# The remaining fields' rows, summed by DMA gathers that add, in the stage OR

## The chip, the cores and the metric

One core of one Trainium2 chip. The metric is the device time of one execution in microseconds (us). The kernel is written in Bass: each engine has its own program, in order, and the programs meet at semaphores only.

## What is computed

The embedding rows of eight fields go through a "logic tower", whose result goes with 16 dense values through a small top network. Cut to what matters:

```python
e = stack([tbl_f[ids[:, f]] for f in range(8)], axis=1)          # 512 x 8 x 1024
t = tanh(relu(e[:, not_idx] @ Wn1 + bn1) @ Wn2 + bn2)            # NOT: fields 2, 3
iv = e.at[:, not_idx].set(t)
and_out = relu(concat(iv[:, pairs 0-1, 2-3]) @ Wa1 + ba1) @ Wa2 + ba2
or_out  = relu(concat(iv[:, 4], iv[:, 5]) @ Wo1 + bo1) @ Wo2 + bo2
remaining = 1 - processed                                        # fields in no pair: 6, 7
z = (and_out.sum(1) + or_out.sum(1) + einsum('bfh,f->bh', iv, remaining)) / count
h = relu(concat(z, dense) @ W_top1 + b_top1)
y = relu(h @ W_top2 + b_top2) @ W_top3
```

The indices of the fields are inputs, so the kernel works out on the chip which fields remain. With these inputs 6 and 7 do, and neither NOT result is among them. All is float32.

## The kernel before

The 512 rows of the batch are four batch tiles `bt` of 128. Activations lie transposed in SBUF: `fld` and `acc` hold regions of [128, 8, 512] (8 tiles of features, 512 of batch). Products keep float32 precision by splitting each operand: x_hi (rounded) and x_lo (the rest), w_hi and w_lo, and `three` issues three matmuls of 128x128 on 128x512 per piece.

A step t works on one weight tile of 128x1024 (512 KB). Steps 0 to 55 are NOT1, NOT2 and AND, seven products of sums each (some weights are made by adding DMAs, issued by POOL); 56 to 71 (`W_OR` = 56) are OR; 72 to 87 (`W_MIX` = 72) are MIX, the second linear layer of AND and OR, which ends in `mm`; then come top1 and top2. For each step SP loads the weights (`load_plain`), ACT makes w_hi (`split_w`), DVE makes w_lo (its own `split_w`), x goes the same way, and PE issues 24 matmuls. The rings for weights and x have three places (`RING`): SP loads tile t + 3 once DVE has split tile t, ACT splits tile t once PE is done with tile t - 3.

Fields are gathered by POOL with indirect DMAs. `gather_quarters(u)` fetches unit u (slot, batch tile) in four quarters into `nat` and DVE's `turn(u)` (L860) transposes it to its region; units 22 and 23 are turned at t = 57 and 59, and `turn_at` gives all the places.

The remaining fields (L431, L966): after the last unit POOL gathers, for f = 0 to 7 and bt = 0 to 3, the row of every field from the one long `table` into `rem_rows` (region 2), each once DVE has used the last one of that tile (`rem_used`). From t = 60 (`REM_FIRST`) DVE does two `rem_add` per step: the row times `rem_e[f]` (1 if the field remains and is no NOT), added to `rem_sum` (region 4). All eight fields are gathered, whatever remains. Then POOL stores `rem_sum` to `rem_dram` (L468) and loads it back so that each 32x32 block of the transpose finds its part (L471); DVE transposes it (`turn_rem`, L985, at MIX's steps 10 to 13) and adds it to `z_base` (`add_rem`, L990, steps 11 to 14). `z_base` is region 0, which `weight_nots` (L977, steps 2 to 5) has made from the two NOT results and the weights `rem_t`. `make_z` (L1039) adds the MIX product and `mix_bias`.

The order of each engine's work is written out by hand in its loop over the steps; nothing is moved by a scheduler.

Of the kernel before, what the change touches and what calls it, by code (L numbers as in the profile page):

```python
# [16 lines left out]
Q = 4  # L17
# [21 lines left out]
def logic_tower(nc, dense, setup_ints, quarter_ids, table, Wn1, Wn2, Wa1, Wa2, Wo1, Wo2, Wt1, Wt2, bias_cols, out):  # L39
# [94 lines left out]

    REM_FIRST = 60
    N_REM = NF * BT

    with ExitStack() as ctx:
# [3 lines left out]
        def sem(name):  # L142
            return ctx.enter_context(nc.semaphore(name))
# [27 lines left out]
        rem_rows = flat(fld[:, 2, :, :]).rearrange("p (t h) -> p t h", t=BT)  # L171
        rem_sum = flat(fld[:, 4, :, :]).rearrange("p (t h) -> p t h", t=BT)
        z_base = fld[:, 0, :, :]
        top_out = fld[:, 3, 0:M2, :]
# [23 lines left out]
        rows_f = scratch(BT * 2).rearrange("p (t s) -> p t s", t=BT)  # L198
        quadrant = scratch(1)
        q_ids_i = scratch(BT * Q * NF, I32).rearrange("p (t f) -> p t f", f=NF)  # L200
        q_ids_f = scratch(BT * Q * NF).rearrange("p (t f) -> p t f", f=NF)
# [54 lines left out]
        z_ready = sem("z_ready")  # L256
        rem_used = sem("rem_used")
# [4 lines left out]
        mix_step = sem("mix_step")  # L262
        not_mixed = sem("not_mixed")
        tail_filled = sem("tail_filled")
# [129 lines left out]
        def _(pool):  # L394
# [35 lines left out]

            def rem_gather(f, bt):  # L431
                if f:
                    pool.wait_ge(rem_used, (f - 1) * BT + bt + 1)
                gather(rem_rows[:, bt, :], table, field_rows_i[:, bt, f:f + 1], rem_in[bt])

# [3 lines left out]
            for p in range(KP[NOT1]):  # L439
                add_to_chain(NOT1, 1, p)  # L440
            pool.wait_ge(rows_ready, 3)
            for t in range(W_OR):
                n, i, p = product_of(t)
                if i in (1, 2):
                    add_to_chain(n, i + 1, p)
                if t + 4 < W_OR and t + 4 >= FIRST[NOT2] and product_of(t + 4)[1] == 1:
                    add_to_chain(product_of(t + 4)[0], 1, product_of(t + 4)[2])
                if t + 2 < W_OR and product_of(t + 2)[1] == 4:
                    add_to_plain(product_of(t + 2)[0], product_of(t + 2)[2])
                if t + 2 in turn_at:  # L450
                    gather_quarters(turn_at[t + 2])
            for t in range(W_OR, W_OR + KT):
                if t + 2 in turn_at:
                    gather_quarters(turn_at[t + 2])
            pool.wait_ge(used, pair(AND, 6, 3) + 1)
            for f in range(NF):
                for bt in range(BT):
                    rem_gather(f, bt)
            pool.wait_ge(turned, len(UNITS))
# [6 lines left out]
            for bt in range(BT):  # L466
                pool.wait_ge(rem_used, (NF - 1) * BT + bt + 1)
                pool.dma_start(rem_dram[:, bt, :], rem_sum[:, bt, :]).then_inc(rem_stored, 16)  # L468
            pool.wait_ge(rem_stored, 16 * BT)
            for i in range(Q):  # L470
                pool.dma_start(  # L471
                    rem_rows[i * R:(i + 1) * R, :, :].rearrange("r t (g c) -> r t g c", g=Q),
                    rem_dram[:, :, i * (H // Q):(i + 1) * (H // Q)].rearrange("(g r) t c -> r t g c", g=Q),
                ).then_inc(rem_back, 16)

# [155 lines left out]
        def _(act):  # L631
# [93 lines left out]
            def split_or_x(x):  # L725
# [3 lines left out]
                act.activation(flat(x_hi[:, x % RING, :, :]), field_b(reg, slot, p), ACT.Copy).then_inc(x_hi_ready, 1)  # L729

            for k in range(2 * KT):
                t = W_OR + k
                if t == W_OR + 2:
                    finish(AND, 6)
                split_w(t)
                if k % 2 == 0:
                    split_or_x(X_OR + k // 2)

            for j, m in enumerate(ORDER):
# [55 lines left out]
        def _(dve):  # L795
# [87 lines left out]
            split_w(1)  # L883
            dve.tensor_copy(field_rows_i[:, :, :], ids_f).then_inc(rows_ready, 1)

# [18 lines left out]
            link(dve.tensor_tensor(no_not, is_field[:, 0, :], is_field[:, 1, :], ALU.max))  # L904
            link(dve.tensor_scalar(no_not, no_not, -1.0, 1.0, ALU.mult, ALU.add))
            link(dve.tensor_tensor(rem_e[:, :], remains, no_not, ALU.mult))

            for a in range(2):
# [56 lines left out]

            def rem_add(r):  # L966
                f, bt = divmod(r, BT)
                dve.wait_ge(rem_in[bt], 16 * (f + 1))
                if f == 0:
                    dve.tensor_scalar(rem_sum[:, bt, :], rem_rows[:, bt, :], rem_e[:, 0:1], None,  # L970
                                      ALU.mult).then_inc(rem_used, 1)
                    return
                dve.wait_ge(rem_used, r - BT + 1)
                dve.scalar_tensor_tensor(rem_sum[:, bt, :], rem_rows[:, bt, :], rem_e[:, f:f + 1],  # L974
                                         rem_sum[:, bt, :], ALU.mult, ALU.add).then_inc(rem_used, 1)

            def weight_nots(m):  # L977
                t0, t1 = flat(fld[:, 0, 2 * m:2 * m + 2, :]), flat(fld[:, 1, 2 * m:2 * m + 2, :])
                dve.tensor_scalar(t0, t0, rem_t[:, 0:1], None, ALU.mult).then_inc(mix_step, 1)
                dve.wait_ge(mix_step, m + 1)  # L980
                dve.scalar_tensor_tensor(t0, t1, rem_t[:, 1:2], t0, ALU.mult, ALU.add).then_inc(not_mixed, 1)  # L981

            rem_turn = flat(fld[:, 5, :, :]).rearrange("p (t k b) -> p t k b", t=BT, k=KT)

            def turn_rem(bt):  # L985
                dve.wait_ge(rem_back, 16 * Q)
                dve.transpose(rem_turn[:, bt, :, :].rearrange("p k (g r) -> p g k r", g=Q),
                              rem_rows[:, bt, :].rearrange("p (g c k) -> p g k c", g=Q, k=KT)).then_inc(rem_turned, 1)

            def add_rem(bt):  # L990
                dve.wait_ge(not_mixed, KT // 2)
                dve.wait_ge(rem_turned, bt + 1)
                to = z_base[:, :, bt * P:(bt + 1) * P]
                dve.tensor_tensor(to, to, rem_turn[:, bt, :, :], ALU.add).then_inc(rem_mixed, 1)

            def split_x_plain(x, src):
# [4 lines left out]
            for k in range(2 * KT):  # L1001
                t = W_OR + k
                split_w(t)
                if k % 2 == 0:
                    x = X_OR + k // 2
                    split_x_plain(x, field_b(reg, 6 + k // KT, k % KT // 2))
                if t in turn_at:
                    turn(turn_at[t])
                if k == 0:
                    and_sum(0)  # L1010
                if k == 3:
                    and_sum(1)
                if t >= REM_FIRST:
                    rem_add(2 * (t - REM_FIRST))
                    rem_add(2 * (t - REM_FIRST) + 1)

            for k in range(2 * KT):
                t = W_MIX + k
                split_w(t)
                if k % 2 == 0:  # L1020
                    split_x_plain(X_MIX + k // 2, flat(acc[:, k // KT, k % KT:k % KT + 2, :]))
                r = 2 * (t - REM_FIRST)
                if r < N_REM:
                    rem_add(r)
                    rem_add(r + 1)
                if k in (2, 3, 4, 5):
                    weight_nots(k - 2)
                if k in (10, 11, 12, 13):
                    turn_rem(k - 10)
                if k in (11, 12, 13, 14):  # L1030
                    add_rem(k - 11)
                if k == 10:
# [6 lines left out]
            def make_z(j):  # L1039
                m = ORDER[j]  # L1040
                if j == 0:
                    dve.wait_ge(bias_ready, 1)
                    dve.wait_ge(rem_mixed, BT)
                dve.wait_ge(mix_done, j + 1)
                dve.scalar_tensor_tensor(z_base[:, m, :], mm[:, m // KH, m % KH, :], mix_bias[:, m:m + 1],
                                         z_base[:, m, :], ALU.add, ALU.add).then_inc(z_made, 1)

# [70 lines left out]
```

## Time and profile before

| | |
|---|---|
| median of 3 runs | 538.92 us (538.59 to 539.44) |
| the profiled execution | 540.11 us |
| its span | 538.3 us |
| PE busy | 528.5 us, 98% |
| DVE, ACT, POOL busy | 388.5, 233.3, 244.2 us |
| DMA | 95.62 MB, mean 178 GB/s |

Times in the rows are from the start of the span. "Busy" does not count waiting or the issuing of DMAs on SP. A row of a timeline is start, duration, engine, line, operation, output<-input, and in brackets the idle time before it and what ended it. PE's matmul rows overlap, so the distance between starts is the rate.

### The profile page before, as it was taken

What the parts mean: (1) busy time and instruction counts of PE and PEld (TensorE: products, weight loads), DVE (VectorE), ACT (ScalarE), POOL (GpSimd) and SP (SyncE); (2) the same over time, 40 slices, a digit from 0 to 9 for tenths busy, and PEclk for the clock granted to TensorE, in tenths of its full rate; (3) what the DMA queues carried; (4) which work ended last, traced back from release to release, by engine and by line L of the source; (5) the groups of instructions that cost most, each with busy time, mean ns of one, the idle gap of its engine ahead of it and who ended that gap; (6) DMA issues with size and microseconds to landing.
All of it is one profiled execution on the core that took longest, in us unless ns stands there. A gap on an engine that the chain in (4) does not pass through costs nothing.

```text
span 538.3 us, 6047 instructions
## 1 busy us (share of the span) xinstructions
PE 528.5 (98%) x2354; PEld 436.8 (81%) x2354; DVE 388.5 (72%) x364; ACT 233.3 (43%) x252; POOL 244.2 (45%) x191
## 2 busy tenths in 40 slices
PE   7799999999999999999999999999999999999998
PEld 7588888888888888888888888888888878888885
DVE  5576888786778798755877886976873995694742
ACT  2344846654557534434444464323232623322422
POOL 5218808238435785673444868645453640000000
PEclk9699999999999999999999999999999999999999
DMA  7967959469486778766554545888885789432200
GB/s 233 366 113 128 218 159 217 141 103 181 146 279 180 181 181 157 133 128 131 146 167 117 167 123 163 297 282 294 301 289 196 238 291 239 146 118 78 80 0 0
DMA packets 37983, 95.62 MB, mean 178 GB/s; under 512 B 4470, under 2 KB 5110, under 8 KB 37954
## 3 DMA queue, kind: packets, MB, share of 16 engines
q0 software_dynamic: 20416, 54.74, 40.3%
q1 hardware_dynamic: 17250, 40.40, 23.0%
q8 instruction: 18, 0.29, 0.2%
q10 hardware_dynamic: 288, 0.09, 0.1%
q14 instruction: 11, 0.09, 0.1%
HBM read 93.12 MB, written 2.10 MB: 177 GB/s over the span
## 4 chain that ended last, share of the span: by engine, by line
PE 91%; DVE 3%; DMA 3%; ACT 2%; issue 1%; POOL 0%; SPq 0%; DVEq 0%; ACTq 0%
PE mm L481 30%; PE mm L483 30%; PE mm L482 30%; DMA fld<-table,field_rows_i 2%; DMA w_ring<-Wn 1%; PE mm L492 1%; ACT w_hi L646 1%; ACT acc L743 1%; DVE fld L974 0%; DVE w_lo L809 0%; PE mm L626 0%; POOL fld L402 0%; DVE fld L981 0%; DVE x_lo L998 0%; DVE x_lo L820 0%
## 5 line engine op out<-in xcount | busy, mean ns | idle before, releaser
L481 PE MATMUL mm<-x_hi,w_hi 128*128 128x512 f32 x744 | 291.1, 391 | 3.1 <-DVE x_lo L820 2.9
L482 PE MATMUL mm<-x_lo,w_hi 128*128 128x512 f32 x744 | 290.6, 391 | 0.0
L483 PE MATMUL mm<-x_hi,w_lo 128*128 128x512 f32 x744 | 290.4, 390 | 0.0
L481 PEld LDWEIGHTS mm<-x_hi,w_hi 128*128 128x128 f32 x744 | 140.3, 189 | 33.2 <-ACT fld L699 3.3
L402 POOL DMA_INDIRECT nat<-table,quarter_rows x96 | 137.9, 1436 | 60.2 <-DVE fld L868 33.1
L483 PEld LDWEIGHTS mm<-x_hi,w_lo 128*128 128x128 f32 x744 | 140.4, 189 | 29.4
L482 PEld LDWEIGHTS mm<-x_lo,w_hi 128*128 128x128 f32 x744 | 140.4, 189 | 29.1
L646 ACT ACTIVATE w_hi<-w_ring 128x1024 fp32r<-128x1024 f32 x69 | 73.1, 1062 | 183.4 <-PE mm L483 173.0
L809 DVE TENSOR_TENSOR w_lo<-w_ring,w_hi 128x1024 fp32r<-128x1024 f32 x69 | 84.0, 1218 | 70.5 <-ACT w_hi L646 70.4
L402 POOL DMA_INDIRECT fld<-table,field_rows_i x32 | 45.9, 1433 | 45.1 <-DVE fld L974 34.8
L868 DVE STREAM_TRANSPOSE fld<-nat 128x1024 f32<-128x1024 f32 x24 | 51.7, 2154 | 5.8 <-DMA nat<-table,quarter_rows 5.8
L646 ACT ACTIVATE w_hi<-w_sum 128x1024 fp32r<-128x1024 f32 x24 | 25.4, 1060 | 59.6 <-PE mm L483 50.2
L809 DVE TENSOR_TENSOR w_lo<-w_sum,w_hi 128x1024 fp32r<-128x1024 f32 x24 | 29.2, 1217 | 28.4 <-ACT w_hi L646 28.4
L672 ACT ACTIVATE x_hi<-fld 128x1024 fp32r<-128x1024 f32 (+1 forms) x40 | 41.9, 1047 | 5.5 <-DVE fld L847 2.0
L421 POOL DMA_DIRECT2D w_sum<-Wn x12 | 15.5, 1340 | 52.4 <-DVE w_lo L809 30.5
L822 DVE TENSOR_TENSOR x_lo<-fld,x_hi 128x1024 fp32r<-128x1024 f32 x30 | 36.6, 1221 | 1.5 <-ACT x_hi L672 1.4
L974 DVE SCALAR_TENSOR_TENSOR fld<-fld,rem_e 128x1024 f32<-128x1024 f32 x28 | 34.8, 1279 | 0.8 <-DMA fld<-table,field_rows_i 0.8
L421 POOL DMA_DIRECT2D w_sum<-Wa x12 | 15.6, 1354 | 15.6 <-DVE w_lo L809 11.2
L857 DVE TENSOR_TENSOR acc<-mm,acc 128x1024 f32<-128x1024 f32 x12 | 14.1, 1213 | 4.7 <-PE mm L483 4.7
L691 ACT ACTIVATE acc<-acc,bias 128x512 f32<-128x512 f32 x24 | 15.3, 710 | 1.6 <-DVE acc L857 1.6
L820 DVE SCALAR_TENSOR_TENSOR x_lo<-fld,x_hi 128x1024 fp32r<-128x1024 f32 x10 | 12.2, 1222 | 4.3 <-ACT x_hi L672 4.3
L672 ACT ACTIVATE x_hi<-acc 128x1024 fp32r<-128x1024 f32 x14 | 14.7, 1048 | 0.4 <-DVE acc L838 0.3
(111 smaller groups left out, 282.7 us busy)
## 6 DMA issues: line engine op xcount, KB each, us to landing
w_ring<-Wa SPq DMA_DIRECT2D x24, 512.0 KB, 4.3
w_ring<-Wo SPq DMA_DIRECT2D x24, 512.0 KB, 4.9
w_ring<-Wn SPq DMA_DIRECT2D x16, 512.0 KB, 4.8
w_sum<-Wn POOLq DMA_DIRECT2D x12, 512.0 KB, 5.9
w_sum<-Wa POOLq DMA_DIRECT2D x12, 512.0 KB, 6.0
w_ring<-Wt SPq DMA_DIRECT2D x5, 512.0 KB, 3.6
w_sum<-Wn SPq DMA_DIRECT2D x4, 512.0 KB, 7.8
w_ring<-Wn POOLq DMA_DIRECT2D x4, 512.0 KB, 8.5
```

The costliest lines, as they stand in the source:

```text
L402: pool.indirect_dma_start(rows, None, tab, bass.IndirectOffsetOnAxis(ap=index, axis=0)).then_inc(signal, 16)
L421: pool.dma_start(as_pair(w_sum[:, c, :]), weight_block(n, mh, kh, p), accum_op=ALU.add).then_inc(chain_added[c], 16)
L481: pe.matmul(bank, wh, xh, start=first, stop=False, skip_group_check=True)
L482: pe.matmul(bank, wh, xl, start=False, stop=False, skip_group_check=True)
L483: return pe.matmul(bank, wl, xh, start=False, stop=last, skip_group_check=True)
L646: act.activation(w_hi[:, t % RING, :], w_source(t), ACT.Copy).then_inc(w_hi_ready, 1)
L672: act.activation(flat(x_hi[:, t % RING, :, :]), src, ACT.Copy, scale=sign).then_inc(x_hi_ready, 1)
L691: act.activation(to, to if i < 6 else mm[:, even(n), m, :], func, bias=bias[:, c:c + 1], scale=-1.0 if i == 3 else 1.0).then_inc(finished, 1)
L809: dve.tensor_tensor(w_lo[:, t % RING, :], w_source(t), w_hi[:, t % RING, :].bitcast(F32), ALU.subtract).then_inc(w_ready, 1)
L822: dve.tensor_tensor(lo, src, hi, ALU.subtract).then_inc(x_ready, 1)
L868: dve.transpose(to.rearrange("p k (g r) -> p g k r", g=Q), nat[:, u % 2, :].rearrange("p (g c k) -> p g k c", g=Q, k=KT)).then_inc(turned, 1)
L974: dve.scalar_tensor_tensor(rem_sum[:, bt, :], rem_rows[:, bt, :], rem_e[:, f:f + 1], rem_sum[:, bt, :], ALU.mult, ALU.add).then_inc(rem_us ...
```

## The change

- The index of a field that does not remain (or is a NOT) is replaced by `ZERO_ROW`, a row of zeros that is put behind the table on the host. DVE does this in the setup, with three small operations in place of one cast: index = (id - ZERO_ROW) * rem_e + ZERO_ROW.
- With that no weighting is needed. Field 0 is gathered into `rem_sum`, and fields 1 to 7 are gathered with an add in the DMA (`compute_op=ALU.add`) onto it, each waiting for the landing of the last one of its batch tile (`rem_in`). POOL issues field 0 at t = 54, and field f at t = 56 + f. DVE's `rem_add` is gone.
- Store and load back come right behind on POOL, ahead of the dense inputs. DVE's `turn_rem` stands at steps `REM_TURN`: t = 70, 71 (OR's last two), 73 and 75; `add_rem` at 71, 72, 74, 76. The transposed rows go to region 3.
- `z_base` is region 2 and is made in OR: ACT writes bias + `rem_t[0]` * first NOT (`make_base`, OR's steps 3 to 10), DVE adds `rem_t[1]` * second NOT (`add_not`, steps 5, 7, 9, 11). `make_z` adds only the product.

```diff
+    ZERO_ROW = table.shape[0] - 1
+    REM_FIRST = W_OR + 1
+    REM_TURN = (W_OR + 14, W_OR + 15, W_MIX + 1, W_MIX + 3)
+    REM_ADD = (W_OR + 15, W_MIX + 0, W_MIX + 2, W_MIX + 4)
...
-            def rem_gather(f, bt):
-                if f:
-                    pool.wait_ge(rem_used, (f - 1) * BT + bt + 1)
-                gather(rem_rows[:, bt, :], table, field_rows_i[:, bt, f:f + 1], rem_in[bt])
+            def rem_gathers(f):
+                if f == 0:
+                    pool.wait_ge(rows_ready, 3)
+                    pool.wait_ge(t_made, made[pair(AND, 6, KP[AND] - 1)])
+                    pool.wait_ge(x_ready, pair(AND, 5, KP[AND] - 1) + 1)
+                for bt in range(BT):
+                    index = bass.IndirectOffsetOnAxis(ap=field_rows_i[:, bt, f:f + 1], axis=0)
+                    if f == 0:
+                        pool.indirect_dma_start(rem_sum[:, bt, :], None, table, index).then_inc(rem_in[bt], 16)
+                    else:
+                        pool.wait_ge(rem_in[bt], 16 * f)
+                        pool.indirect_dma_start(rem_sum[:, bt, :], None, table, index,
+                                                compute_op=ALU.add).then_inc(rem_in[bt], 16)
...
                 if t + 2 in turn_at:
                     gather_quarters(turn_at[t + 2])
+                if t == W_OR - 2:
+                    rem_gathers(0)
             for t in range(W_OR, W_OR + KT):
                 if t + 2 in turn_at:
                     gather_quarters(turn_at[t + 2])
-            pool.wait_ge(used, pair(AND, 6, 3) + 1)
-            for f in range(NF):
-                for bt in range(BT):
-                    rem_gather(f, bt)
+                if REM_FIRST <= t < REM_FIRST + NF - 1:
+                    rem_gathers(t - REM_FIRST + 1)
+            for bt in range(BT):
+                pool.wait_ge(rem_in[bt], 16 * NF)
+                pool.dma_start(rem_dram[:, bt, :], rem_sum[:, bt, :]).then_inc(rem_stored, 16)
+            pool.wait_ge(rem_stored, 16 * BT)
+            for i in range(Q):
+                pool.dma_start(
+                    rem_sum[i * R:(i + 1) * R, :, :].rearrange("r t (g c) -> r t g c", g=Q),
+                    rem_dram[:, :, i * (H // Q):(i + 1) * (H // Q)].rearrange("(g r) t c -> r t g c", g=Q),
+                ).then_inc(rem_back, 16)
...
+            def make_base(m):
...
+                act.activation(z_base[:, m, :], fld[:, 0, m, :], ACT.Identity, bias=mix_bias[:, m:m + 1],
+                               scale=rem_t[:, 0:1]).then_inc(base_made, 1)
...
                 if k % 2 == 0:
                     split_or_x(X_OR + k // 2)
+                if 3 <= k < 3 + KT:
+                    make_base(k - 3)
...
-            dve.tensor_copy(field_rows_i[:, :, :], ids_f).then_inc(rows_ready, 1)
...
+            step(dve.tensor_scalar(rem_rows_f, ids_f, float(-ZERO_ROW), None, ALU.add))
             link(dve.tensor_tensor(rem_e[:, :], remains, no_not, ALU.mult))
+            link(dve.tensor_tensor(rem_rows_f, rem_rows_f, rem_e[:, :].unsqueeze(1).to_broadcast([P, BT, NF]), ALU.mult))
+            dve.tensor_scalar(field_rows_i[:, :, :], rem_rows_f, float(ZERO_ROW), None, ALU.add).then_inc(rows_ready, 1)
...
+            def remaining(t):
+                if t in REM_TURN:
+                    turn_rem(REM_TURN.index(t))
+                if t in REM_ADD:
+                    add_rem(REM_ADD.index(t))
...
-                if t >= REM_FIRST:
-                    rem_add(2 * (t - REM_FIRST))
-                    rem_add(2 * (t - REM_FIRST) + 1)
+                if k in (5, 7, 9, 11):
+                    add_not((k - 5) // 2)
+                remaining(t)
...
-                dve.scalar_tensor_tensor(z_base[:, m, :], mm[:, m // KH, m % KH, :], mix_bias[:, m:m + 1],
-                                         z_base[:, m, :], ALU.add, ALU.add).then_inc(z_made, 1)
+                dve.tensor_tensor(z_base[:, m, :], mm[:, m // KH, m % KH, :], z_base[:, m, :],
+                                  ALU.add).then_inc(z_made, 1)
```

## Rows read from the trace of the kernel before

**Rows 1.** The page: busy time by engine, and the chain that ended last
```profile
PE 528.5 (98%) x2354; PEld 436.8 (81%) x2354; DVE 388.5 (72%) x364; ACT 233.3 (43%) x252; POOL 244.2 (45%) x191
...
PE 91%; DVE 3%; DMA 3%; ACT 2%; issue 1%; POOL 0%; SPq 0%; DVEq 0%; ACTq 0%
```
**Rows 2.** Whom PE waited for: us in total, times, longest
```profile
PE mm L481 <- DVE x_lo L820: 2.9, 1, 2.9
...
PE mm L481 <- DVE x_lo L998: 0.2, 1, 0.2
```
**Rows 3.** Busy time by stretch: the first products, and OR
```profile
core 0: us, PE busy (x) PEld busy (x) DVE busy (x) ACT busy (x) POOL busy (x), PEclk, DMA share, GB/s
...
16.00:26.00 10.00, 7.11 (x19) 5.44 (x19) 4.66 (x10) 4.80 (x5) 2.56 (x2) 0.50 1.03 393
...
331.00:418.00 87.00, 87.00 (x386) 71.99 (x384) 60.26 (x51) 28.14 (x32) 43.97 (x33) 1.00 0.79 269
```
**Rows 4.** Timeline of ACT: AND's last product evicted, OR's first bank evicted
```profile
331.34 2.43 ACT L691 ACTIVATE acc<-mm,bias 128x512 f32<-128x512 f32 x4 [4.37 <-PE mm L483]
...
413.68 0.69 ACT L743 ACTIVATE acc<-mm,bias 128x512 f32<-128x512 f32 x1 [10.56 <-PE mm L483]
```
**Rows 5.** Timeline of DVE in the setup
```profile
9.36 0.17 DVE L884 CAST field_rows_i<-fld 128x32 int32<-128x32 f32 x1
...
17.44 1.22 DVE L933 COPY fld<-mm 128x1024 f32<-128x1024 f32 x1
```
**Rows 6.** Timeline of POOL: last gather of unit 21, first of 22, last of 23
```profile
316.54 1.05 POOL L402 DMA_INDIRECT nat<-table,quarter_rows  x1 [0.30 <-issue]
320.50 4.82 POOL L402 DMA_INDIRECT nat<-table,quarter_rows  x1 [2.91 <-DVE fld L868]
...
336.07 0.95 POOL L402 DMA_INDIRECT nat<-table,quarter_rows  x1 [0.30 <-issue]
```
**Rows 7.** Timeline of DVE: `turn(22)`, x of tile 58, split 70, x of tile 72
```profile
334.12 2.16 DVE L868 STREAM_TRANSPOSE fld<-nat 128x1024 f32<-128x1024 f32 x1 [4.19 <-DMA nat<-table,quarter_rows]
...
337.32 1.25 DVE L998 TENSOR_TENSOR x_lo<-fld,x_hi 128x1024 fp32r<-128x1024 f32 x1
...
397.71 1.23 DVE L809 TENSOR_TENSOR w_lo<-w_ring,w_hi 128x1024 fp32r<-128x1024 f32 x1 [1.82 <-ACT w_hi L646]
...
416.88 1.23 DVE L998 TENSOR_TENSOR x_lo<-acc,x_hi 128x1024 fp32r<-128x1024 f32 x1 [0.30 <-ACT x_hi L750]
```
**Rows 8.** Busy time by stretch: plain weight loads only, then adding loads only
```profile
22.00:25.00 3.00, 3.00 (x8) 2.32 (x8) 0.00 (x0) 0.34 (x1) 2.32 (x2) 0.50 1.05 397
52.00:58.00 6.00, 6.00 (x28) 4.96 (x27) 2.37 (x2) 4.18 (x4) 5.01 (x5) 1.00 1.13 204
```
**Rows 9.** The page's DMA issues: count, KB each, median us to landing
```profile
w_sum<-Wa POOLq DMA_DIRECT2D x12, 512.0 KB, 6.0
```
**Rows 10.** Timeline of POOL: last store, first load back; then that line's landings
```profile
436.35 0.53 POOL L468 DMA_DIRECT2D rem_dram<-fld x1 [1.06 <-DVE fld L974]
442.20 3.03 POOL L471 DMA_DIRECT2D fld<-rem_dram x4 [5.31 <-DMA rem_dram<-fld]
...
L471 POOL DMA_DIRECT2D fld<-rem_dram x4: 722/742/843, 442.2 to 444.5; - x4
...
DMA to landing us min/median/max: 5.1/11.0/15.7
```
**Rows 11.** DMA queues (packets, MB, share) in 52:58, then two in 446:460
```profile
q0 software_dynamic: 630, 1.22, 113.5%
...
q0 software_dynamic: 443, 1.57, 50.8%
q1 hardware_dynamic: 508, 1.89, 50.1%
```
**Rows 12.** Timeline of DVE: a transpose of `turn_rem`
```profile
465.88 2.12 DVE L987 STREAM_TRANSPOSE fld<-fld 128x1024 f32<-128x1024 f32 x1
```
**Rows 13.** The chain in order of time: matmuls before and after 26 us
```profile
23.69 0.43 PE mm L483
...
26.90 0.23 PE mm L483
```

More of the change, by code:

```diff
@@ L132, in logic_tower @@
                        range(len(UNITS))))
-    REM_FIRST = 60
-    N_REM = NF * BT
+    ZERO_ROW = table.shape[0] - 1
+    REM_FIRST = W_OR + 1
+    REM_TURN = (W_OR + 14, W_OR + 15, W_MIX + 1, W_MIX + 3)
+    REM_ADD = (W_OR + 15, W_MIX + 0, W_MIX + 2, W_MIX + 4)
     with ExitStack() as ctx:
@@ L170, in logic_tower @@
         rows_nat = fld[:, 2:4, :, :].rearrange("p r k b -> p (r k b)").rearrange("p (u h) -> p u h", h=H)
-        rem_rows = flat(fld[:, 2, :, :]).rearrange("p (t h) -> p t h", t=BT)
         rem_sum = flat(fld[:, 4, :, :]).rearrange("p (t h) -> p t h", t=BT)
-        z_base = fld[:, 0, :, :]
+        rem_turn = flat(fld[:, 3, :, :]).rearrange("p (t k b) -> p t k b", t=BT, k=KT)
+        z_base = fld[:, 2, :, :]
         top_out = fld[:, 3, 0:M2, :]
@@ L199, in logic_tower @@
         quadrant = scratch(1)
+        rem_rows_f = scratch(BT * NF).rearrange("p (t f) -> p t f", f=NF)
         q_ids_i = scratch(BT * Q * NF, I32).rearrange("p (t f) -> p t f", f=NF)
@@ L256, in logic_tower @@
         z_ready = sem("z_ready")
-        rem_used = sem("rem_used")
         rem_stored = sem("rem_stored")
@@ L261, in logic_tower @@
         rem_mixed = sem("rem_mixed")
-        mix_step = sem("mix_step")
-        not_mixed = sem("not_mixed")
+        base_made = sem("base_made")
+        base_added = sem("base_added")
         tail_filled = sem("tail_filled")
@@ L440, in _ @@
                 add_to_chain(NOT1, 1, p)
-            pool.wait_ge(rows_ready, 3)
+            pool.wait_ge(rows_ready, 2)
             for t in range(W_OR):
@@ L465, in _ @@
                 pool.dma_start(dense_w_raw[at:at + ND + 1, :], Wt1[H:H + ND + 1, :]).then_inc(dense_in, 16)
[L466 to L474, printed above, removed]
         @block.tensor
@@ L729, in split_or_x @@
                 act.activation(flat(x_hi[:, x % RING, :, :]), field_b(reg, slot, p), ACT.Copy).then_inc(x_hi_ready, 1)
+            def make_base(m):
+                if m == 0:
+                    act.wait_ge(bias_ready, 1)
+                    act.wait_ge(finished, 32)
+                    act.wait_ge(x_ready, pair(AND, 6, KP[AND] - 1) + 1)
+                act.activation(z_base[:, m, :], fld[:, 0, m, :], ACT.Identity, bias=mix_bias[:, m:m + 1],
+                               scale=rem_t[:, 0:1]).then_inc(base_made, 1)
             for k in range(2 * KT):
@@ L964, in and_sum, with add_not @@
                                       ALU.add).then_inc(and_made, 1)
[L966 to L983, printed above, removed]
+            def add_not(m):
+                dve.wait_ge(base_made, 2 * m + 2)
+                to = flat(z_base[:, 2 * m:2 * m + 2, :])
+                dve.scalar_tensor_tensor(to, flat(fld[:, 1, 2 * m:2 * m + 2, :]), rem_t[:, 1:2], to, ALU.mult,
+                                         ALU.add).then_inc(base_added, 1)
             def turn_rem(bt):
@@ L987, in turn_rem @@
                 dve.transpose(rem_turn[:, bt, :, :].rearrange("p k (g r) -> p g k r", g=Q),
-                              rem_rows[:, bt, :].rearrange("p (g c k) -> p g k c", g=Q, k=KT)).then_inc(rem_turned, 1)
+                              rem_sum[:, bt, :].rearrange("p (g c k) -> p g k c", g=Q, k=KT)).then_inc(rem_turned, 1)
             def add_rem(bt):
-                dve.wait_ge(not_mixed, KT // 2)
+                dve.wait_ge(base_added, KT // 2)
                 dve.wait_ge(rem_turned, bt + 1)
@@ L1021, in _ @@
                     split_x_plain(X_MIX + k // 2, flat(acc[:, k // KT, k % KT:k % KT + 2, :]))
[L1022 to L1031, printed above, removed]
+                remaining(t)
                 if k == 10:
@@ L1041, in make_z @@
                 if j == 0:
-                    dve.wait_ge(bias_ready, 1)
                     dve.wait_ge(rem_mixed, BT)
                 dve.wait_ge(mix_done, j + 1)
-                dve.scalar_tensor_tensor(z_base[:, m, :], mm[:, m // KH, m % KH, :], mix_bias[:, m:m + 1],
-                                         z_base[:, m, :], ALU.add, ALU.add).then_inc(z_made, 1)
+                dve.tensor_tensor(z_base[:, m, :], mm[:, m // KH, m % KH, :], z_base[:, m, :],
+                                  ALU.add).then_inc(z_made, 1)
             def split_z(j):
@@ L1102 @@
         "quarter_ids": by_run,
-        "table": np.concatenate(tables).reshape(-1, H_TILES, P).transpose(0, 2, 1).reshape(-1, H_TILES * P),
+        "table": np.concatenate(tables + [np.zeros_like(tbl_0[:1])]).reshape(-1, H_TILES, P).transpose(0, 2, 1).reshape(-1, H_TILES * P),
         "Wn1": L0_rec_Wn1, "Wn2": L0_rec_Wn2, "Wa1": L0_rec_Wa1, "Wa2": L0_rec_Wa2,
```

## The prediction

> **What bounds the kernel now.** I read the page's busy times and its chain first, then who PE waited for, then the stages, then the timelines of ACT, DVE and POOL about the stage OR. PE is busy 98% of the span and the chain that ended last is 91% PE [rows 1]. Behind its start PE waits once, for 0.2 us, in MIX [rows 2]. So there is next to nothing to win, and the question is whether the change makes PE wait. In OR the granted clock is 1.00 throughout [rows 3]. ACT sees PE end the last weight tile of AND at 331.34 and the first bank of OR at 413.68 [rows 4]: between them lie 15 weight tiles of 24 matmuls and 3 more, 363 in 82.3 us, 0.227 each, so a weight tile takes 5.44 us. Tile t = W_OR + k starts on PE at 331.3 + 5.44 k; the last, t = 71, at 412.95.
>
> The profiled execution took 540.1 us, its span is 538.3, the median is 538.9. I sum against 540.1 and take off 1.2 at the end.
>
> **What goes away.** DVE loses 32 steps of `rem_add` and the four scalings of `weight_nots`; ACT gains eight activations of 128x512. In OR, ACT is busy 28 of 87 us and DVE 60 of 87 [rows 3], and PE waits for neither, so both edits are worth nothing by themselves; if ACT had no room, a weight tile would come 0.6 us later, against some 8 us by which the splits lead. What can be won is the 0.2 us wait in MIX [rows 2]. `make_z` swaps one operation for another of the same size: 0.
>
> **The setup.** On DVE one cast of 0.17 us [rows 5] goes and three small operations come, the last on 32 columns like the cast, the two others of the same width; links add about as much as in the rest of that list. Net two operations of 0.17 us, and they are in front of the copy at 17.44 [rows 5], on which the first product depends (the 2.9 us wait of PE [rows 2] ends with DVE). Cost 0.35 us; bounds 0 (hidden by the PE transposes, which ended 0.4 us before) and 0.6.
>
> **The start of the new gathers.** POOL ends the gathers of unit 21 at 317.6 [rows 6]. It then had nothing until 320.50. Now the four gathers of field 0 stand there, ahead of units 22 and 23. They may start at 318, when the last `make_t` is done. A POOL gather takes 0.95 us undisturbed and much longer while DVE runs operations with two inputs (the 4.82 us of the gather at 320.50 [rows 6]), so they meet what unit 22 met, and unit 22 then starts at 331 and unit 23 ends at about 341, not 337 [rows 6]. DVE stands at `turn(22)` ahead of `split_w(58)`: the transpose came at 334.12 and the last operand for tile 58 began at 337.32, ready at 338.5 [rows 7]. Unit 22 now lands near 338, so that is ready at 342.4, and PE wants it at 331.3 + 2 x 5.44 = 342.2. Cost 0.2 us, bounds 0 and 2. Field 1, the first that adds, starts at 341; DVE is busy until 350, which holds POOL up; I let the adding gathers run in a row from 345.
>
> **The adding gathers, the main term.** Nothing in this trace gathers and adds. The nearest are the adding loads of weights, same bytes (512 KB) and same queue. Alone on the DMA engines they move 204 GB/s, where plain loads move 397 [rows 8]; an adding 512 KB thus takes 0.524 MB / 204 = 2.57 us, a plain one 1.32. There are 7 fields x 4 tiles = 28. Each gather waits only for the landing of its own tile's last one, and three others are queued meanwhile, so the DMA engines set the pace, not POOL (1.25 us an issue) and not the latency. Weights go on at one 512 KB load per 5.44 us, which leaves 1 - 1.32/5.44 = 0.757 of the engines: 3.40 us per gather.
>
> Where that ends: DVE reaches `turn_rem(0)` behind `split_w(70)` and the x of tile 70, which began at 397.71 [rows 7], so at 400. There it waits for the rows to be back from DRAM, and behind it stand `split_w(71)`, for which PE waits, every later split, and through `w_ready` SP's later loads. So the weights stop at about 404. Until then (404 - 345)/3.40 = 17.4 gathers are done; the other 10.6 have the engines to themselves: 27.2 us, to 431.2. A landing comes some 2 us behind the moving (6.0 us from issue to landing of an adding load [rows 9], less 1.3 for the issue and 2.6 for moving): 433.2.
>
> Then the store and the way back. The last store went out at 436.35, all were in DRAM at 442.20 [rows 10]: 6 us, to 439.2. The four loads back began at 442.20, and the last landed 15.7 us after 444.5, at 460.2 [rows 10], 18.0 us later; but weights took half of the engines in that time (50.1% of 14 us, 7.0 us [rows 11]), and weights stand still now: 11.0 us, to 450.2.
>
> From there DVE needs one transpose of 2.12 us [rows 12] and 1.23 us for `split_w(71)` [rows 7] before PE goes on. In time would be 412.95 - 3.35 = 409.6. **The stall is 450.2 - 409.6 = 40.6 us.** Behind it, `turn_rem(1)` and `add_rem(0)` (2.1 + 1.2) stand ahead of the split of MIX's first tile, whose x began at 416.88 [rows 7] and was ready at 418.1, 0.25 us before PE's 418.35: 0.6 us more. From W_MIX on DVE has nothing else and catches up.
>
> **The clock.** After the idle time at its start PE was granted 0.50, which is 1.2 of 2.4 GHz, from 16 to 26 us [rows 3]: matmuls 0.43 us apart until 25.8, then 0.23 [rows 13]. That cost 14 x 0.2 = 2.8 us there; 10 us at half would cost 5. PE never stood for 40 us in this trace. I take 4, bounds 0 and 5.
>
> **The sum.** 540.1 + 40.6 + 0.6 + 4 + 0.35 + 0.2 - 0.2 = 585.65; less 1.2: **584 us**.
>
> **Whether an adding gather costs twice a plain one.** The adding packets of the trace are 2 KB (630 packets, 1.22 MB [rows 11]); a gathered row is 4 KB. Per 2 KB packet on one of 16 engines, 397 GB/s is 82 ns and 204 GB/s is 161 ns. The extra 78 ns may grow with the bytes (my sum) or be one fixed piece per packet. Then a 4 KB packet takes 165 + 78 = 243 ns, not 321, and a gather 1.95 us: 2.58 between the weights, 22.9 of them by 404, 5.1 more to 414, T = 414 + 2 + 6 + 11 = 433, stall 23.4, time 567. I take the first: 161 is within 2% of twice 82, which a fixed piece would have to hit by chance.
>
> The Trainium skill (Collectives: The Full Stack, section The bandwidth ceiling: the fold count and why AG ≠ RS ≠ AR) has a reason for it: a sum by the DMA engines issues two reads per piece, on the ring that is the bottleneck, where a copy issues one. By that rule the extra grows with the bytes; it is told of transfers between cores, and the trace agrees for 2 KB packets. By that it would be 584, with a fixed piece 567.
>
> The Trainium skill (DMA: Bandwidth & Descriptors, section Anatomy of one DMA — SWDGE (gpsimd) path) gives a DMA about 2.0 us and its bytes at 436 GB/s, whatever it does on the way, which is the next rival. The 204 GB/s speak against it.
>
> **Rivals.**
> 1. *Adding costs a fixed piece per packet*: 567, above. Chance 0.17.
> 2. *Adding gathers move like plain ones*: 1.32 us, 1.74 between weights, 28 of them from 345 to 394; 396 landed, 402 stored, back 11 to 18 us later at 413 to 420, as the weights are still running. Stall 3 to 10 us, the clock perhaps 1: 543 to 551. For it: the plain gathers of before ran beside the weights without harm. Against it: 204 GB/s. Chance 0.08.
> 3. *The zero row is a hot spot.* Six of the eight fields are paired or negated, so their gathers read one and the same 4 KB of DRAM 512 times per field. No row shows this. The slowest reads here, the loads back in strips, moved 1.57 MB in 50.8% of 14 us, 221 GB/s [rows 11]; at that rate the read costs 2.37 us, not 1.32, an adding gather 3.62. Of those there are 20 (fields 1 to 5), and 8 at 2.57: by 404 12.3 are done, 7.7 x 3.62 + 8 x 2.57 bring 452.5, T = 471.5, stall 61.9, time 605. Chance 0.12.
> 4. *Not slower: the rows are back before DVE asks.* The point is T = 409.6, so the last landing at 390.6: from 345 that is 1.63 us per gather between weights, 1.23 alone, 425 GB/s; from 341, 391 GB/s. It needs adding at the full rate of plain loads and an early start, or a zero row that is read faster than others. Then only the small terms stand: 538.9 + 0.35 + 0.2 - 0.2 = 539.3. Chance 0.06.
> That the change doesn't do what it says would need DVE not to wait; its wait for all four loads stands ahead of `split_w(71)` in program order, and I see no way round.
>
> **How the numbers follow.** Forecast (575 to 592) 0.55, rivals 0.17, 0.08, 0.12, 0.06, anything else 0.02. About 0.2% is what a measurement of this kernel tells from no change. Slower by over that: 0.94; within it 0.04; faster 0.02. The range runs from 548, in the middle of rival 2, to 604, which takes in rival 3 up to its price; it leaves out some 0.17.
>
> **What would show it.** Right: one wait of PE for DVE of some 40 us near 413, ended by the chain loads back, transpose, `split_w(71)`; adding gathers 3.4 us apart to 404 and 2.6 after; about 204 GB/s in 410 to 430; POOL waiting for the gathers, not for DVE; the granted clock at 0.50 after the wait. Rival 1: 1.9 us apart; rival 3: fields 1 to 5 slower than 6 and 7. Wrong altogether if the loads back land before 410. A wait of PE of over 2 us near 342 would make unit 22 the larger cost.

## The result and the profile after

| | before | changed |
|---|---|---|
| median | 538.92 us (538.34 to 539.72, 5 runs) | 584.06 us (582.73 to 587.49, 5 runs) |
| profiled execution | 540.11 us | 587.49 us |
| its span | 538.3 us | 585.6 us |

The ratio is 1.0843, with a 95% interval of 1.0809 to 1.0877: 45 us, or 8%, slower. The profiled execution is the longest of the five, so its terms are compared below with its own span: 585.6 - 538.3 = 47.3 us more.

The page of the changed kernel: busy times, then PE, the granted clock and the DMA share in 40 slices of 14.6 us, and the chain by engine.

```profile
PE 530.9 (91%) x2354; PEld 438.8 (75%) x2354; DVE 348.8 (60%) x330; ACT 239.5 (41%) x260; POOL 252.8 (43%) x191
...
PE   7699999999999999999999999999200799999998
...
PEclk9799999999999999999999999999855699999999
DMA  7957677576778776747354769999997242232200
...
PE 70%; DMA 17%; POOL 6%; DVE 4%; issue 2%; ACT 1%; SPq 0%; DVEq 0%; ACTq 0%
```

PE's work is the same (530.9 us against 528.5 in [rows 1]), but there is a hole of three slices, from 410 to 454. DVE lost 40 us of busy time, and it bought nothing. DMA and POOL now stand in the chain, which was 91% PE.

Who waited for whom in the changed kernel (us in total, times, longest):

```profile
ACT acc L766 <- PE mm L495: 55.5, 1, 55.5
DVE fld L1000 <- DMA fld<-rem_dram: 53.6, 1, 53.6
PEld mm L493 <- DVE w_lo L832: 44.4, 1, 44.4
PE mm L493 <- DVE w_lo L832: 44.0, 1, 44.0
...
POOL fld L445 <- DMA fld<-table,field_rows_i: 31.4, 22, 3.3
```

L1000 is `turn_rem`, L832 `split_w`, L445 the adding gather. Read from below: POOL waits 22 times for the landing of an adding gather, DVE once for the rows' way back, PE once for the split behind it. In [rows 2] PE waited for DVE once behind its start, 0.2 us.

DVE's timeline in the changed kernel shows that one wait: the split of tile 70, the x of tile 70, then nothing for 53.6 us, the transpose, and `split_w(71)`:

```profile
398.65 1.23 DVE L832 TENSOR_TENSOR w_lo<-w_ring,w_hi 128x1024 fp32r<-128x1024 f32 x1 [4.21 <-ACT w_hi L658]
399.80 1.28 DVE L1017 TENSOR_TENSOR x_lo<-fld,x_hi 128x1024 fp32r<-128x1024 f32 x1
454.69 2.00 DVE L1000 STREAM_TRANSPOSE fld<-fld 128x1024 f32<-128x1024 f32 x1 [53.61 <-DMA fld<-rem_dram]
456.62 1.18 DVE L832 TENSOR_TENSOR w_lo<-w_ring,w_hi 128x1024 fp32r<-128x1024 f32 x1
```

POOL's timeline in the changed kernel: the first and the third adding gather, the ninth and the 19th, the 20th and the 28th, the last store, the loads back.

```profile
342.69 2.62 POOL L445 DMA_INDIRECT fld<-table,field_rows_i  x1 [0.31 <-issue]
...
347.49 7.05 POOL L445 DMA_INDIRECT fld<-table,field_rows_i  x1 [0.30 <-issue]
...
369.99 1.53 POOL L445 DMA_INDIRECT fld<-table,field_rows_i  x1 [1.35 <-DMA fld<-table,field_rows_i]
...
403.16 1.54 POOL L445 DMA_INDIRECT fld<-table,field_rows_i  x1 [1.79 <-DMA fld<-table,field_rows_i]
406.65 1.54 POOL L445 DMA_INDIRECT fld<-table,field_rows_i  x1 [1.95 <-DMA fld<-table,field_rows_i]
...
427.02 1.54 POOL L445 DMA_INDIRECT fld<-table,field_rows_i  x1 [1.13 <-DMA fld<-table,field_rows_i]
...
436.81 0.53 POOL L473 DMA_DIRECT2D rem_dram<-fld  x1 [1.95 <-DMA fld<-table,field_rows_i]
441.83 2.94 POOL L476 DMA_DIRECT2D fld<-rem_dram  x4 [4.49 <-DMA rem_dram<-fld]
```

From the ninth to the 19th a gather takes 3.32 us, beside the weights. From the 20th to the 28th, without them, it takes 2.55 us.

The same kernel by stretch (columns as in [rows 3]), with adding gathers alone, then the restart; and the DMA queue in 414 to 428:

```profile
414.00:428.00 14.00, 0.00 (x0) 0.00 (x0) 0.00 (x0) 0.00 (x0) 8.66 (x6) 0.68 1.07 211
460.00:464.00 4.00, 4.00 (x11) 3.07 (x11) 3.31 (x4) 3.96 (x6) 0.00 (x0) 0.56 0.25 76
```

```profile
q0 software_dynamic: 814, 2.96, 106.7%
```

Adding gathers alone move 211 GB/s; adding weight loads moved 204 [rows 8]. The granted clock falls while PE stands (0.68 on the mean of 414 to 428) and is 0.56 in 460 to 464, when PE is busy again.

### The profile page after: what moved, and what is told of

Its sections match the earlier page's. It is cut to its first block, busy times and chain, and to the rows that moved or that the text cites. A ratio compares the mean times of both kernels' runs of the same rounds, so it can differ in the third digit from the quotient of the medians.

```text
span 585.6 us, 5995 instructions
## 1 busy us (share of the span) xinstructions
PE 530.9 (91%) x2354; PEld 438.8 (75%) x2354; DVE 348.8 (60%) x330; ACT 239.5 (41%) x260; POOL 252.8 (43%) x191
## 4 chain that ended last, share of the span: by engine, by line
PE 70%; DMA 17%; POOL 6%; DVE 4%; issue 2%; ACT 1%; SPq 0%; DVEq 0%; ACTq 0%
PE mm L493 23%; PE mm L495 23%; PE mm L494 23%; DMA fld<-table,field_rows_i 14%; POOL fld L445 2%; POOL fld L442 2%; POOL nat L405 2%; DMA fld<-rem_dram 2%; DMA w_ring<-Wn 1%; DMA rem_dram<-fld 1%; DVE w_lo L832 1%; PE mm L504 1%; ACT w_hi L658 0%; DVE fld L891 0%; DVE fld L1000 0%
## 5 line engine op out<-in xcount | busy, mean ns | idle before, releaser
L405 POOL DMA_INDIRECT nat<-table,quarter_rows x96 | 129.4, 1348 | 60.0 <-DVE fld L891 33.3
L832 DVE TENSOR_TENSOR w_lo<-w_ring,w_hi 128x1024 fp32r<-128x1024 f32 x69 | 84.2, 1221 | 99.0 <-ACT w_hi L658 98.9
L445 POOL DMA_INDIRECT fld<-table,field_rows_i x28 | 53.0, 1892 | 33.2 <-DMA fld<-table,field_rows_i 31.4
L832 DVE TENSOR_TENSOR w_lo<-w_sum,w_hi 128x1024 fp32r<-128x1024 f32 x24 | 29.2, 1218 | 29.3 <-ACT w_hi L658 29.3
L1000 DVE STREAM_TRANSPOSE fld<-fld 128x1024 f32<-128x1024 f32 x4 | 8.3, 2085 | 53.6 <-DMA fld<-rem_dram 53.6
L766 ACT ACTIVATE acc<-mm,bias 128x512 f32<-128x512 f32 x8 | 5.5, 688 | 55.7 <-PE mm L495 55.5
```

What stands on the lines that cost most here:

```text
L405: pool.indirect_dma_start(rows, None, tab, bass.IndirectOffsetOnAxis(ap=index, axis=0)).then_inc(signal, 16)
L445: pool.indirect_dma_start(rem_sum[:, bt, :], None, table, index, compute_op=ALU.add).then_inc(rem_in[bt], 16)
L832: dve.tensor_tensor(w_lo[:, t % RING, :], w_source(t), w_hi[:, t % RING, :].bitcast(F32), ALU.subtract).then_inc(w_ready, 1)
```

## The experiments

**1. The step of MIX for the transposes.** Is the wait all of the loss?

```diff
-    REM_TURN = (W_OR + 14, W_OR + 15, W_MIX + 1, W_MIX + 3)
-    REM_ADD = (W_OR + 15, W_MIX + 0, W_MIX + 2, W_MIX + 4)
+    REM_TURN = tuple(W_MIX + k for k in (10, 11, 12, 13))
+    REM_ADD = tuple(W_MIX + k for k in (11, 12, 13, 14))
```

> The changed kernel with one edit: turn_rem and add_rem stand again where the kernel before had them, at MIX's steps 10 to 14; the adding gathers, the zero row and z_base stay. Theory (the loss is DVE's wait for the loads back, which stands ahead of split_w(71), and nothing else): the adding gathers run at 3.3 to 3.4 us each to the end, the last lands near 446, the loads back near 468, where DVE comes by at about 466; PE's wait of 44 us is gone, the granted clock stays at 1.00, and the time is 539.3, between 538.9 and 541. Rival (adding gathers hold up the weight loads, so that part of the loss is contention): ACT waits for w_ring loads in OR and MIX, and the time stays above 542.

Measured: 539.44 us (538.88 to 542.21, 10 runs), ratio 1.0022 (1.0003 to 1.0041). With the program of gathers, adds, stores and way back unchanged, 44.6 of the 45.1 us are gone by moving eight DVE operations in program order. PE has no wait behind its start. The rows were back by 462, some 6 us earlier than I expected, and DVE came to them at 468.7. ACT waits for `w_ring` 6.3 us in total, at 425 and 430, within its lead; in the kernel before it waits for `w_ring` 7.3 us, at 453 and 457. So the wait that the rival spoke of has moved, has not grown, and reaches nobody. One thing was not expected: six executions lie at 538.9 to 539.7, four at 541.1 to 542.2. ACT's waits in this kernel had a row that the kernel before has not:

```profile
ACT tail_x L789 <- DMA nat<-Wt: 10.4, 1, 10.4
```

The change also moved the small loads of the dense values behind the way back on POOL. ACT's conversion of them stands ahead of MIX's splits. Experiments 8 to 10 come back to it.

**2. Plain gathers.** The gathers of fields 1 to 7 overwrite instead of adding.

```diff
-                        pool.indirect_dma_start(rem_sum[:, bt, :], None, table, index,
-                                                compute_op=ALU.add).then_inc(rem_in[bt], 16)
+                        pool.indirect_dma_start(rem_sum[:, bt, :], None, table, index).then_inc(rem_in[bt], 16)
```

> The changed kernel with the add left out of the gathers of fields 1 to 7: they overwrite, each still waiting for its tile's last landing, so the sum of rows is left out of the result (the last field alone goes into z). Theory (the pace is that of the DMA engines, and adding costs 328 ns per 4 KB packet and engine where plain costs 159): gathers 1.7 to 2 us apart beside the weights, the 28 of them over by 395 to 403, loads back at 413 to 424, PE's wait 3 to 14 us, time 543 to 553. Rival (POOL's issue or the waits per tile set the pace): gathers stay over 3 us apart beside the weights and the time stays above 575.

Measured: 553.43 us (2 runs), ratio 1.0271 (1.0248 to 1.0293). In the profile PE's wait is 11.3 us, not 44.0, and the gathers are 1.98 us apart (the ninth at 357.12, the 28th at 394.75):

```profile
PE mm L492 <- DVE w_lo L831: 11.3, 1, 11.3
```

So adding itself costs some 31 of the 45 us by the medians. The two profiled waits differ by 32.7 us, of which some 4 are an earlier start: the first of these gathers began at 337.31, not 342.69. That plain gathers come faster, at the same waits and from the same queue, speaks for the DMA engines as what sets the pace. A plain gather takes POOL 0.94 us, an adding one 1.54; both are well under the distance between them. Even at the plain rate the rows come too late for step 70.

**3. Real rows.** No field gets the zero row.

```diff
-            link(dve.tensor_tensor(rem_rows_f, rem_rows_f, rem_e[:, :].unsqueeze(1).to_broadcast([P, BT, NF]), ALU.mult))
+            link(dve.tensor_tensor(rem_rows_f, rem_rows_f, rem_rows_f, ALU.max))
```

> The changed kernel with the row numbers of all fields left as they are, so that every gather reads 128 different rows and none the zero row; paired fields' rows are then summed too, so z is another sum. Theory (reading one row 512 times per field costs nothing): 584 as the changed kernel, within 1.5 us, 28 adding gathers 3.3 us apart beside weights and 2.55 without. Rival (the zero row is a hot spot, or is read faster than others): fields 1 to 5 come faster by up to 1 us a gather and the time falls below 578, or slower and it rises above 590.

Measured: 582.27 us (578.65 to 586.43, 4 runs), ratio 1.0784 (1.0726 to 1.0842), which overlaps the interval of the changed kernel. The times scatter too much for the 1.5 us that I wrote, but the pace decides it: 3.29 us a gather beside the weights (ninth to 19th) against 3.32, and 2.51 without them (21st to 28th) against 2.51. So reading one row 512 times per field cost nothing here, and gained nothing.

**4. Two fields fewer**, and **5. four fewer.**

```diff
+    SKIP = 2
...
-                    index = bass.IndirectOffsetOnAxis(ap=field_rows_i[:, bt, f:f + 1], axis=0)
+                    index = bass.IndirectOffsetOnAxis(ap=field_rows_i[:, bt, f + SKIP:f + SKIP + 1], axis=0)
...
-                if REM_FIRST <= t < REM_FIRST + NF - 1:
+                if REM_FIRST <= t < REM_FIRST + NF - 1 - SKIP:
...
-                pool.wait_ge(rem_in[bt], 16 * NF)
+                pool.wait_ge(rem_in[bt], 16 * (NF - SKIP))
```

> The changed kernel without the gathers of fields 0 and 1 (both read only zeros here): 20 adding gathers, not 28, begun at the same places. Theory (each adding gather moved after 404, with the engines to itself, costs PE 2.55 us): 8 x 2.55 = 20.4 us less than the changed kernel, 563.7, between 561 and 566; PE's wait 24 us. Rival (the store, the way back and the clock make most of the loss): a fall of less than 15 us.

Measured: 560.88 us (559.20 to 564.52, 4 runs), ratio 1.0421 (1.0373 to 1.0469). PE's wait is 18.5 us:

```profile
PE mm L494 <- DVE w_lo L833: 18.5, 1, 18.5
```

The fall is 23.2 us by the medians, 20.4 was expected, and 26.8 by the two profiled spans. What the surplus fits is the start of the gathers, which I had not thought of. POOL in this kernel, the third adding gather and the eighth:

```profile
342.52 1.54 POOL L446 DMA_INDIRECT fld<-table,field_rows_i  x1 [0.30 <-issue]
...
357.90 1.53 POOL L446 DMA_INDIRECT fld<-table,field_rows_i  x1 [2.13 <-DMA fld<-table,field_rows_i]
```

In the changed kernel the third took 7.05 us, and the eighth went out at 366.51, 8.6 us later. The first adding gather began at 337.69 here, though nothing in the edit touches what stands before it, so this is a difference between executions (more on it below) and not the work of the two fields. At 0.77 us for each us of start (below), the 8.6 make 6.6 us, by an estimate; the fall by the spans was 6.4 us more than expected.

> The changed kernel without the gathers of fields 0 to 3 (all zeros here): 12 adding gathers. Theory: they are all moved beside the weights, 12 x 3.36 from 350 to 391, landed 393, stored 399, loads back 15 to 18 us later at 414 to 417, so PE waits 4 to 8 us: 542 to 548. It does not reach the time of before, as the threshold is 409.6. Rival (the loss goes in proportion to the gathers, 44 us x 12/28 = 19): 558.

The same edit with `SKIP = 4`. Measured: 539.88 us (538.72 to 545.58, 10 runs), ratio 1.0041 (1.0018 to 1.0064). My number was too high, since the last store went out at 386.94 and the rows were back at 407.7, not at 414 to 417; the profiled execution has no wait of PE in OR:

```profile
407.73 2.12 DVE L1001 STREAM_TRANSPOSE fld<-fld 128x1024 f32<-128x1024 f32 x1 [8.73 <-DMA fld<-rem_dram]
409.77 1.19 DVE L833 TENSOR_TENSOR w_lo<-w_ring,w_hi 128x1024 fp32r<-128x1024 f32 x1
```

DVE waits 8.7 us here and it costs nothing: OR began at 330.27 on PE, so tile 71 was due at 411.9, the threshold, 3.35 us earlier, was 408.55, and the rows made it by 0.8 us. This is the threshold of the prediction's rival 4, reached here by taking work away. That executions which miss it by a little make the tail up to 545.58 is my reading; none of them was profiled. The rival in proportion to the gathers, 558, falls.

**6. The setup alone**, in the kernel before.

```diff
-            dve.tensor_copy(field_rows_i[:, :, :], ids_f).then_inc(rows_ready, 1)
...
+            step(dve.tensor_scalar(rem_rows_f, ids_f, float(-ZERO_ROW), None, ALU.add))
             link(dve.tensor_tensor(rem_e[:, :], remains, no_not, ALU.mult))
+            link(dve.tensor_tensor(rem_rows_f, rem_rows_f, rem_e[:, :].unsqueeze(1).to_broadcast([P, BT, NF]), ALU.mult))
+            dve.tensor_scalar(field_rows_i[:, :, :], rem_rows_f, float(ZERO_ROW), None, ALU.add).then_inc(rows_ready, 1)
```

> The kernel before with the index arithmetic of the setup and the zero row alone (three small DVE operations for one cast); gathers with weights and rem_add as before, now of the zero row where a field does not remain. Theory: the two net operations stand ahead of DVE's first copy, on which PE's first product hangs: 0.35 to 0.6 us slower than before, 539.3 to 539.5. Rival (hidden by the PE transposes): within 0.1 us of before.

Measured: 539.43 against 538.90 us (12 and 35 runs), ratio 1.0009 (1.0000 to 1.0019). 0.5 us, as far as 12 runs can tell it from nothing. In its profile the first product begins at 20.11, only 0.2 us later than in the kernel before.

**7. The small setup operations moved**, in the kernel before. The block from `paired` to `mix_bias` (L899 to L930) goes behind the first two x splits:

```diff
+            dve.wait_ge(transposed, 2 * BT)
+            dve.tensor_copy(flat(fld[:, 0, 4:6, :]), banks(even(NOT1), 0, 2)).then_inc(raw_dve, 1)
+            split_x(0)
+            split_x(1)
             link(dve.tensor_reduce(paired, is_field[:, 2:N_SLOTS, :].rearrange("p s f -> p f s"), AX.X, ALU.max))
...
-            dve.wait_ge(transposed, 2 * BT)
-            dve.tensor_copy(flat(fld[:, 0, 4:6, :]), banks(even(NOT1), 0, 2)).then_inc(raw_dve, 1)
-            split_x(0)
-            split_x(1)
```

> The kernel before with DVE's small setup operations from paired to mix_bias moved behind the first two x splits, into the 9 us in which DVE waits for PE's transposes there. Theory (these some 25 operations, not the gathered rows, end the start): the first product starts 0.5 to 2 us earlier, some of it given back since matmuls run at the granted clock of 0.50 there; 0.4 to 1.5 us faster, 537.4 to 538.5. Rival (the rows end the start anyway): within 0.2 us of before.

Measured: 538.73 us (537.25 to 539.97, 12 runs), ratio 0.9994 (0.9983 to 1.0005). Inconclusive by the time. The profile shows OR begun at 329.67, 1.7 us earlier than in [rows 4], and a wait of 1.0 us in MIX, the one that was 0.2 us in [rows 2], now larger; I read it so that PE comes earlier and DVE's `rem_add` does not, which was not tried.

**8. Experiment 1 with that move.**

> The changed kernel with turn_rem and add_rem at MIX's steps 10 to 14 as in the first experiment and the small setup operations moved behind the first two x splits. Theory: the gain of both, no wait in MIX and an earlier start: 537.2 to 538.5, as fast as the kernel before with the same move or 0.2 us faster. Rival (the adding gathers cost something in MIX that the first experiment shows): 0.3 us or more slower than that.

Measured: 538.35 us (536.90 to 540.97, 12 runs), ratio 0.9992 (0.9979 to 1.0006): inconclusive too, with a wide scatter. The profiled execution is a long one, 540.31, and its waits in MIX name the cause:

```profile
ACT tail_x L789 <- DMA nat<-Wt: 12.8, 1, 12.8
...
PE mm L493 <- DVE w_lo L832: 2.0, 1, 2.0
```

**9. Experiment 1 with the dense loads ahead of the stores**, and **10. that with the setup moved.**

```diff
+            pool.wait_ge(turned, len(UNITS))
+            pool.memset(dense_raw, 1.0).then_inc(tail_filled, 1)
...
+                pool.dma_start(dense_w_raw[at:at + ND + 1, :], Wt1[H:H + ND + 1, :]).then_inc(dense_in, 16)
             for bt in range(BT):
                 pool.wait_ge(rem_in[bt], 16 * NF)
                 pool.dma_start(rem_dram[:, bt, :], rem_sum[:, bt, :]).then_inc(rem_stored, 16)
```

> The first experiment's kernel with POOL's six loads of dense values and their weights put ahead of the stores instead of behind the loads back. In the first experiment ACT waited 10.4 us in MIX for such a load, and some of its executions took 541 to 542 us where the others took 539. Theory (in those ACT's wait for the dense loads, which stand behind the rows' way back, ahead of MIX's next split, reaches PE): the wait of ACT for nat is gone and the executions lie together: median 539.0, none over 540.5. Rival (the spread comes from elsewhere): the same spread as the first experiment, some of ten over 541.

Measured: 539.84 us (538.48 to 540.98, 11 runs), ratio 1.0012 (1.0003 to 1.0021). ACT's wait for `nat` is gone; nine of the eleven executions lie within 0.6 us (539.42 to 540.02) where experiment 1 had two groups some 2.5 us apart. One is at 540.98, over the limit that I gave. So the dense loads are the likely cause of the second group; no execution of that group was profiled, but experiment 8's shows the same wait reaching PE. The median missed: 539.84, not 539.0. It lies 0.7 us over the kernel before, where the faster group of experiment 1 lay 0.1 over; the setup of experiment 6 accounts for about 0.5, and why this kernel is not as fast as that group stays open.

> The kernel of the run before in this call, with the small setup operations moved behind the first two x splits. The eighth experiment, which had this move without the dense loads first, reached OR 1.5 us earlier than the first experiment but lost 2.0 us in MIX to ACT's wait for the dense loads, and 2.3 us of PE waiting for DVE in NOT1. Theory: the loss in MIX goes, the other stays: 537.2 to 538.0, 0.1 to 0.3% faster than before. Rival (an earlier start is given back by the wait in NOT1 and the clock): within 0.1% of before.

Measured: 538.40 us (537.20 to 539.66, 11 runs) against 539.10 (21 runs), ratio 0.9987 (0.9977 to 0.9997). PE's waits in this kernel, all of them:

```profile
PE mm L493 <- DVE x_lo L843: 2.6, 1, 2.6
PE mm L504 <- DMA fld<-table,rows_i: 2.3, 4, 1.2
PE mm L539 <- POOL ident L401: 1.6, 1, 1.6
PE mm L493 <- issue: 0.7, 1, 0.7
```

They all lie before 36 us; the wait of 2.3 us in NOT1 that experiment 8 had, and that I expected to stay, is not there. The kernel is 0.7 us ahead of the kernel before and 45.7 ahead of the changed one, though 0.13% is little and the upper end of its interval is near 1. The fair rival for those 0.7 us is experiment 7, the kernel before with the same move of the setup: its ratio of 0.9994 (0.9983 to 1.0005) overlaps this one. So it is not shown that summing in the DMAs gains anything, only that, placed late, it costs nothing that can be measured. The median is above the range that I gave, by 0.4 us.

## Why the prediction came out, step by step

Forecast 584, measured 584.06. The mechanism was right; the agreement to 0.1 us is luck. Executions of this kernel scatter over 4.8 us, and in the profiled one, the longest, some terms were too small and others too large. Its 47.3 us are 0.7 by which tile 71 was due later on PE (413.7, not 412.95), 44.2 until PE began it at 457.85, and 2.4 behind it. By steps:

| step, as predicted | predicted | in the profiled execution |
|---|---|---|
| setup: first product later | 0.35 | 0.52 (20.46 against 19.94) |
| unit 22 late, PE waits at tile 58 | 0.2 | 0: no wait; `turn(22)` at 338.31, expected at 338 |
| first adding gather | 341, in a row from 345 | 342.69, but the third was out only at 354.5 |
| adding gather beside weights, alone | 3.40, 2.57 | 3.32, 2.55 |
| last landing | 433.2 | 436.5 |
| all stored, rows back | 439.2, 450.2 | 441.8, 454.7 |
| transpose and split until PE | 3.35 | 3.2 |
| PE waits | 40.6 | 44.0 |
| the border to MIX | 0.6 | 0 |
| clock | 4 | 2.4 (from PE's restart to the end 127.75 us, from tile 71 on before 125.35) |

**The bound and the main term** held: the wait has the place that was named, and its chain is adding gathers, store, way back, transpose, split. Experiment 1 shows that the order on DVE makes it, experiment 2 that the adding makes most of its length, experiments 4 and 5 that it goes with the number of gathers and ends at the threshold. The threshold comes out of each profile, as the time at which the rows were back less PE's wait: 454.7 - 44.0 = 410.7, 421.1 - 11.3 = 409.8 in experiment 2, 428.6 - 18.5 = 410.1 in experiment 4, each to some 0.2 us; I had 409.6.

**Twice the price per packet**, not a fixed piece: 814 packets of at most 4 KB in 106.7% of 14 us on 16 engines are 294 ns each, and 331 if the 92 tiny ones among them take next to nothing; my sum had 321, the fixed piece 243. With that rival 1 falls. The Trainium skill (Collectives: The Full Stack, section The bandwidth ceiling: the fold count and why AG ≠ RS ≠ AR) says that an add in the DMA engines issues two reads on one ring. The rates agree, 211 GB/s against 397 for plain loads [rows 8]; that two reads are the cause here, no trace shows. Rival 2, the plain rate, falls by the same row, and its price was about right: experiment 2 gave 553.4, two above its range, as plain gathers came 1.98 us apart and not 1.74. Rival 3 falls by experiment 3. Rival 4 did not occur.

**Mis-sized: the start of the adding gathers.** "I let the adding gathers run in a row from 345" was too early for this execution. With the measured 3.32 and 2.55 us the row begins at about 351, by an estimate: 16 gathers by 404, 12 more to 434.6, landed 2 us later. Each us of a later start moves the end by 2.55 / 3.32 = 0.77 us. But this start is not a fixed figure. POOL's and DVE's programs are the same in experiment 1 until DVE comes to the transposes, past 400 us, and still its profile has, on POOL, the second gather of field 0, then the first adding gather and the 19th:

```profile
319.63 1.87 POOL L442 DMA_INDIRECT fld<-table,field_rows_i  x1 [0.30 <-issue]
...
336.91 4.61 POOL L445 DMA_INDIRECT fld<-table,field_rows_i  x1 [0.30 <-issue]
...
395.38 1.54 POOL L445 DMA_INDIRECT fld<-table,field_rows_i  x1 [2.02 <-DMA fld<-table,field_rows_i]
```

In the changed kernel the second gather of field 0 took 5.28 us, and the fourth 3.90 against 0.94. So the first adding gather began 5.8 us later, and the third was then held for 7.05 us while DVE ran `and_sum(1)` and the splits back to back; the 19th came 7.8 us later than in experiment 1. I had seen such holding in [rows 6] and used it for field 0, but not in full for field 1, and not as something that differs from one execution to the next. It was not tried by itself.

**Mis-sized: the way back.** 12.9 us, not 11.0. Taking weights' share of the queues off the 18.0 us went too far; the store in turn took 5.0, not 6.

**Mis-sized: the clock**, 2.4 and not 4. PE's first 13 matmuls after the wait are about 0.43 us apart, then 0.23, as at the start [rows 13]. The chain of the changed kernel, there:

```profile
457.85 0.79 PE mm L493
458.65 0.43 PE mm L494
...
462.91 0.43 PE mm L495
463.34 0.37 PE mm L493
463.71 0.23 PE mm L494
```

**Failed: the border to MIX.** I charged 0.6 us for `turn_rem(1)` and `add_rem(0)` ahead of the split of tile 72. PE was slow then, and ended tile 71 at about 466.2; the split and x of tile 72 were ready at 464.0. Two costs that I added covered each other.

**Missed: the dense loads.** I did not weigh that they were moved behind the way back on POOL. In the changed kernel PE's long wait hides it. Once that wait is gone, four of ten executions of experiment 1 are 2 to 3 us longer than the others, and by experiments 8 and 9 these loads are the likely cause.

## What to carry to other kernels

When the bound engine is 98% busy, a change off its path can win at most part of the other 2%, and can hurt much more; put a price first on the moment at which each moved step is waited for, and on what is queued behind that wait. A sum made by adding DMAs saved a compute engine's time here at twice the DMA time. If the consumer stands in an in-order queue ahead of work that feeds the bound engine, every microsecond of lateness goes to the end one for one, while the same consumer a few steps later costs nothing. Small loads behind a long chain on one queue are part of the move as well.

## What the runs showed that was not expected

- An adding gather holds POOL 1.54 us undisturbed, a plain one 0.94.
- One gather was held for 7.05 us while DVE was busy without a gap; the same gather, the third that adds, took 1.54 us in experiment 4 and 4.31 in experiment 1. In experiment 4 it began 0.2 us before DVE's `and_sum(1)` and its splits, in the changed kernel 0.1 us behind their start. That this makes the wider scatter of these kernels (4.8 us in the changed kernel, 7.8 in experiment 3, 1.4 in the kernel before) is likely and was not tested.
- The Trainium skill (SBUF — State Buffer, section Who interferes with whom) says that a DVE operation with two inputs in SBUF contends with a GpSimd operation that reads SBUF. The rows agree in part: DVE's last split ended at 353.1 and the gather at 354.5, one gather's time later, but DVE ran another operation with two inputs, `add_not(0)`, from 353.0 to 354.3.
- The clock's price grew little from a wait of 11 us to one of 44: 9, 9 and 13 slow matmuls, each some 0.2 us longer, so 1.8 to 2.6 us, after waits of 11.3, 18.5 and 44.0 us (experiments 2 and 4, and the changed kernel).
